# A graph and mixture-of-experts kernel: the row path of the first layer moved under the first buildings of the adjacency, and the second pass in products of 256 columns

**Profile.** One profiled execution on the slowest core, in us unless ns is written; L12 is line 12 of the kernel. 1 busy time (PEld: TensorE's weight loads), 2 busy tenths in 40 slices (PEclk: granted clock), 3 DMA queues, 4 the chain that ended last, 5 costly groups with the idle time before them and its releaser, 6 DMA issues. The chain is left out here.

```text
span 2301.0 us, 59490 instructions
## 1 busy us (share of the span) xinstructions
PE 1972.5 (86%) x25363; PEld 1877.2 (82%) x25363; DVE 1390.3 (60%) x2666; ACT 1027.3 (45%) x1908; POOL 391.5 (17%) x325
## 2 busy tenths in 40 slices
PE   0555179999999999759999999996999999999994
PEld 0444079999999999648999999986999999999994
DVE  7533299999999999524444444444444444445442
ACT  2432045555555555314343434343555555555552
POOL 1400210000000000002121212122423232232221
PEclk9995589999999999879999999997999999999997
DMA  7200435555555555699988888831423342332224
GB/s 223 66 0 1 141 140 248 233 226 240 251 242 226 232 247 248 229 369 400 378 329 328 330 327 331 327 145 46 101 44 80 74 87 44 82 78 46 42 46 134
DMA packets 108539, 423.58 MB, mean 184 GB/s; under 512 B 23482, under 2 KB 80330, under 8 KB 89294
## 3 DMA queue, kind: packets, MB, share of 16 engines
q1 hardware_dynamic: 74465, 365.61, 41.1%
q0 software_dynamic: 26432, 47.57, 9.5%
q10 hardware_dynamic: 7436, 7.37, 1.0%
HBM read 222.52 MB, written 204.38 MB: 186 GB/s over the span
## 5 line engine op out<-in xcount | busy, mean ns | idle before, releaser
L753 ACT ACTIVATE adj<-psum,evict_scale 128x784 f32<-128x784 f32 x392 | 337.4, 911 | 371.2 <-PE psum L792 370.7
L792 PE MATMUL psum<-key_weight,eq_low 128*128 128x98 f16 x6272 | 341.5, 212 | 30.4 <-DVE key_weight L685 30.4
L792 PEld LDWEIGHTS psum<-key_weight,eq_low 128*128 128x128 f16 x6272 | 314.7, 98 | 59.6 <-issue 42.6
L685 DVE TENSOR_TENSOR key_weight<-eq_high,weights 128x3136 f16<-128x3136 f16 x196 | 356.0, 1816 | 0.0
L915 PE MATMUL psum<-w_parts,h_parts_routed 128*128 128x256 f32 x2544 | 322.4, 287 | 15.9 <-DVE h_parts_routed L933 15.9
L915 PEld LDWEIGHTS psum<-w_parts,h_parts_routed 128*128 128x128 f32 x2544 | 312.6, 194 | 17.3 <-DVE h_parts_routed L933 17.3
L904 PE MATMUL psum<-x_parts_routed,w_parts 128*128 128x256 f32 x2544 | 316.7, 284 | 2.8 <-DVE x_parts_routed L1560 2.8
L904 PEld LDWEIGHTS psum<-x_parts_routed,w_parts 128*128 128x128 f32 x2544 | 311.6, 193 | 3.4 <-DVE x_parts_routed L1560 3.4
L804 PE MATMUL psum<-adj,g 128*64 128x128 f32 x4802 | 312.0, 275 | 0.4 <-ACT adj L753 0.4
L804 PEld LDWEIGHTS psum<-adj,g 128*64 128x64 f32 x4802 | 276.9, 137 | 6.8 <-ACT adj L753 0.6
L933 DVE TENSOR_TENSOR h_parts_routed<-gelu_out_routed,h_parts_routed 128x512 fp32r<-128x512 f32 x212 | 146.3, 692 | 218.9 <-ACT h_parts_routed L927 218.8
(11 more groups left out here) (278 smaller groups left out, 1996.0 us busy)
## 6 DMA issues: line engine op xcount, KB each, us to landing
adjacency<-adj SPq DMA_DIRECT2D x49, 3136.0 KB, 10.7
adj<-adjacency SPq DMA_DIRECT2D x49, 1600.0 KB, 10.3
adj<-adjacency SPq DMA_DIRECT2D x49, 1536.0 KB, 7.2
xin<-expert_rows SPq DMA_DIRECT2D x54, 260.0 KB
x_first<-in_x_dram ACTq DMA_DIRECT2D x4, 1536.0 KB, 20.6
x<-in_x_dram SPq DMA_DIRECT2D x24, 256.0 KB, 10.7
result_sums<-x SPq DMA_DIRECT2D x24, 256.0 KB, 3.2
raw_up<-in_L_ffn_W1p_dram POOLq DMA_DIRECT2D x6, 1024.0 KB, 5.4
```

The lines of the kernel that those rows point to most:

```text
L685: v.tensor_tensor(KW[b][:, :, :, :, :], eqhi[b][:, :, :, :].unsqueeze(1).broadcast_to([P, 4, g8, NB, 2]), w, ALU.mult).then_inc(s_key, 1)
L753: act.activation(o, sums_of.rearrange("p b (k h) -> p h b k", h=NB), ACT.Copy, scale=evs[:, :]).then_inc(s_ev, 1)
L792: last = pe.matmul(o, eqlo[b][:, q, :, r], KW[b][:, 2 * w:2 * w + 2, q, :, r], start=(w == 0), stop=(w == 1))
```

**Old kernel.**

| | us |
|---|---|
| median of 3 runs | 2304.59 (2299.53 to 2305.27) |
| the profiled execution, its own time | 2302.7 |
| span of its profile | 2301.0 |
| TensorE busy in the span | 1972.5 |
| VectorE busy in the span | 1390.3 |
| ScalarE busy in the span | 1027.3 |
| row path, first copy of a turned row to the end of the last | 80.09 to 213.07 |
| first building on VectorE | 222.72 |
| first unit of the first adjacency product of the second pass | near 1007 |

**Computes.**

```python
def gcn_conv(x, src, dst, ew, W, b):
    deg = jax.ops.segment_sum(ew, dst, num_segments=N)
    dis = jnp.where(deg > 0, jax.lax.rsqrt(jnp.maximum(deg, 1e-12)), 0.0)
    norm = dis[src] * ew * dis[dst]
    h = x @ W
    out = jax.ops.segment_sum(norm[:, None] * h[src], dst, num_segments=N)
    return out + b

# _L0_gnn_ref, on layernorm(x): N = 6250, 200000 sorted edges and N self loops, W1 256x64, W2 64x32
h = jax.nn.relu(gcn_conv(x, src, dst, ew, W1, b1))
z = jax.nn.relu(gcn_conv(h, src, dst, ew, W2, b2))
d = jax.nn.relu(z @ Wd1 + bd1)
x_hat = jax.nn.sigmoid(d @ Wd2 + bd2)
# then x = x + x_hat; x = x + ffn(layernorm(x)): a shared FFN (256-1024-256) and the best 2 of 8 experts of the same size
```

**Patch.** In the first stage, the seven batches of windows run one after the other and the layer-norm statistics of the rows are taken between them; x is loaded after the records are stored, to another place. The normalisation, transposition and product of the rows leave this stage for the dense stage, where they go in 25 pairs of tiles between the first 8 buildings. The scaling by the degree moves into ScalarE's copy of the product, the powers of -1/2 go from GpSimd to a chain of small VectorE instructions, and what a missed edge adds is scaled when it is taken. The first pass multiplies two tiles behind the building instead of one. In the second pass both tiles of a unit are multiplied in one run of products of 256 columns at the head of the unit, from one buffer of two tiles that is loaded in quarters, and the folding, scaling and ReLU behind it take both tiles at once; the product that stood between the logits and the counting of slots is gone from there.

```diff
+        def root(v, link, y, x, t):
+
+            link(v.tensor_scalar(y.bitcast(i32), x.bitcast(i32), 1, None, ALU.logical_shift_right))
+            link(v.tensor_scalar(y.bitcast(i32), y.bitcast(i32), -1.0, float(0x5f3759df), ALU.mult, ALU.add))
+            for k in range(3):
+                link(v.scalar_tensor_tensor(out=t, in0=y, scalar=-0.5, in1=x, op0=ALU.mult, op1=ALU.mult))
+                link(v.tensor_tensor(t, t, y, ALU.mult))
+                link(v.scalar_tensor_tensor(out=y, in0=t, scalar=1.5, in1=y, op0=ALU.add, op1=ALU.mult))
+
+        XA = 42
+        xa = Region(at_z, at_g1).tile("x_first", [P, XA, D])
+        late = Region(at_a2, at_end)
+        xb = late.tile("x_last", [P, NB - XA, D])
+
+        def x_of(t):
+            return xa[:, t, :] if t < XA else xb[:, t - XA, :]
 
...
+                for k, (a, b) in enumerate(xpart[:-1]):
+                    sp.dma_start(xa[:, a:b, :], x[a * P:b * P, :].rearrange("(b p) d -> p b d", p=P)).then_inc(s_x[k], 16)
+                sp.wait_ge(s_xpad, 1)
+                sp.dma_start(xb[:, 0:NB - 1 - XA, :], x[XA * P:(NB - 1) * P, :].rearrange("(b p) d -> p b d", p=P)).then_inc(s_x[4], 16)
+                sp.dma_start(xb[0:LASTB, NB - 1 - XA, :], x[(NB - 1) * P:N, :]).then_inc(s_x[4], 16)
                 sp.wait_ge(s_wpad, 1)
...
                 def split(b, c0, n):
                     s = b % 2
-                    act.wait_ge(s_dd, b + 1)
-                    act.activation(cov[s][:, 0:n, :], dd[s][:, 0:n, :], ACT.Square, bias=consts[:, 0:1]).then_inc(s_ach, 1)
+                    act.wait_ge(s_g[b], 16 * n)
+                    for c in range(n):
+                        last = act.activation(cov[s][:, c, :], G[:, c0 + c, :, 1], ACT.Square, bias=middle[:, c0 + c:c0 + c + 1])
...
+                act.wait_ge(s_mid, 1)
                 act.wait_ge(s_scale, 1)
-                for b, c0, n in batches[:3]:
+                for b, c0, n in batches:
                     split(b, c0, n)
-                    copy_keys(b, c0, n)
-                act.wait_ge(s_nm, 1)
-                for t in range(NB):
-                    normalise(t)
-                    if t >= 1:
-                        act.wait_ge(s_h, t)
-                        act.activation(g1[:, t - 1, :], hbank[(t - 1) % 2][:, 0:H], ACT.Copy).then_inc(s_hcopy, 1)
-                    if t % 10 == 9 and t // 10 + 3 < NBATCH:
-                        split(*batches[t // 10 + 3])
-                        copy_keys(*batches[t // 10 + 3])
-                act.wait_ge(s_h, NB)
-                act.activation(g1[:, NB - 1, :], hbank[(NB - 1) % 2][:, 0:H], ACT.Copy).then_inc(s_hcopy, 1)
-                act.wait_ge(s_ta, 3 * NBATCH)
+                    if b >= 1:
+                        copy_keys(*batches[b - 1])
+                copy_keys(*batches[-1])
                 act.wait_ge(s_cov, NBATCH)
...
+                def moments_of(k):
+                    a, b = moments[k]
+                    for j, (p, q) in enumerate(xpart):
+                        if p < b and a < q:
+                            v.wait_ge(s_x[j], 16 if j < 4 else 32)
+                    for t in range(a, b):
+                        last = v.bn_stats(stat[:, t, :], x_of(t))
+                    link(last)
+                    for t in range(a, b):
+                        last = v.bn_aggr(mv[:, t, :], stat[:, t, :])
+                    return last
 
                 def own(b, c0, n):
                     s = b % 2
                     v.wait_ge(s_g[b], 16 * n)
-                    if b >= 2:
-                        v.wait_ge(s_cov, b - 1)
-                        v.wait_ge(s_tr, 6 * (b - 1))
-                    v.tensor_tensor(dd[s][:, 0:n, :], G[:, c0:c0 + n, :, 1], twoc[:, c0:c0 + n].unsqueeze(2).broadcast_to([P, n, P]),
-                                    ALU.subtract).then_inc(s_dd, 1)
-                    v.wait_ge(s_dd, b + 1)
-                    for q in range(2):
-                        last = v.scalar_tensor_tensor(out=wp[s][:, q, 0:n, :], in0=dd[s][:, 0:n, :], scalar=float(q), in1=G[:, c0:c0 + n, :, 2],
-                                                      op0=ALU.is_equal, op1=ALU.mult)
+                    for c in range(c0, c0 + n):
+                        for q in range(2):
...
+                for b, c0, n in batches:
+                    own(b, c0, n)
+                    last = moments_of(b)
+                    rest(b, c0, n)
+                    if b >= 1:
+                        copy_part(*batches[b - 1])
+                copy_part(*batches[-1])
+                link(v.tensor_scalar(tmp[:, :], mv[:, :, 1], EPS, None, ALU.add))
+                root(v, link, rstd[:, :], tmp[:, :], nmr[:, :])
+                v.scalar_tensor_tensor(out=nmr[:, :], in0=mv[:, :, 0], scalar=-1.0, in1=rstd[:, :], op0=ALU.mult, op1=ALU.mult)
                 v.wait_ge(s_cntp, 1)
                 link(v.tensor_reduce(cnt[:, 0:1], bank[0][:, 0:NBATCH], AX.X, ALU.add))
...
             block = c.enter_context(nc.Block())
+            row_bytes, wide_at = D * 4, at_g - at_z
+            under = [t for t in range(XA) if (t + 1) * row_bytes > wide_at and t * row_bytes < wide_at + NB * P * 4]
+            zone_t = [t for t in range(XA) if t * row_bytes < wide_at and t not in under]
+            order = under + zone_t + [t for t in range(NB) if t not in under + zone_t]
+            pairs_of = [order[k:k + 2] for k in range(0, NB, 2)]
+            NPAIR = len(pairs_of)
+            UNDER = -(-len(under) // 2)
+            ZONED = -(-(len(under) + len(zone_t)) // 2)
+            AHEAD = 2
+            EARLY = AHEAD * GPT
+            first_of = [k * NPAIR // EARLY for k in range(EARLY + 1)]
+
+            def early_pairs(g):
+                return range(first_of[g], first_of[g + 1])
+
+            def pair_of(u):
+
+                return u % 2 if u < 2 * EARLY else (u - 2 * EARLY) % 3
+
+            def free_after(u):
+
+                for w in range(u - 1, max(-1, u - 4), -1):
...
+                def copy_x(k):
+                    w = P * len(pairs_of[k])
+                    v.wait_ge(s_t, k + 1)
+                    if k >= 2:
+                        v.wait_ge(s_h, k - 1)
+                    v.tensor_copy(xt[:, k % 2, :, 0:w], bank[4 + k % 2].rearrange("p (k c) -> p k c", k=KD)[:, :, 0:w]).then_inc(s_xt, 1)
...
+                v.tensor_scalar(dis[:, :], degc[:, :], 0.0, None, ALU.is_gt)
+                link(v.tensor_scalar(clipped[:, :], degc[:, :], 1e-12, None, ALU.max))
+                root(v, link, tmp[:, :], clipped[:, :], guess[:, :])
+                v.tensor_tensor(dis[:, :], dis[:, :], tmp[:, :], ALU.mult).then_inc(s_g1, 1)
+                for gg in range(EARLY):
+                    if gg >= 1:
+                        build(gg)
+                    for k in early_pairs(gg):
+                        copy_x(k)
+
...
-                        build(t * GPT + g, g % 2)
-                        if g == 0 and t >= 2:
-                            post(t - 2)
-                post(NB - 2)
-                post(NB - 1)
+                        build(t * GPT + g)
+                        if g == 0 and t == AHEAD + 1:
+                            v.wait_ge(s_dw, 16)
+                            v.wait_ge(s_clear, 1)
+                            m1.onehots(v, take_missed)
+                        if g == 0 and t > AHEAD:
+                            post(t - AHEAD - 1)
+                for t in range(NB - AHEAD - 1, NB):
...
+                def normalise(k):
+                    if k >= 2:
+                        act.wait_ge(s_t, k - 1)
+                    for j, t in enumerate(pairs_of[k]):
+                        last = act.activation(xn[:, k % 2, j, :], x_of(t), ACT.Identity, bias=nmr[:, t:t + 1], scale=rstd[:, t:t + 1])
+                    last.then_inc(s_n, 1)
+
+                def keep(k):
+                    act.wait_ge(s_h, k + 1)
+                    if k == 0:
+                        act.wait_ge(s_g1, 1)
+                    for j, t in enumerate(pairs_of[k]):
+                        last = act.activation(g1[:, t, :], bank[6 + k % 2][:, j * H:(j + 1) * H], ACT.Copy, scale=dis[:, t:t + 1])
+                    last.then_inc(s_hcopy, 1)
...
                     act.activation(g2[:, t, :], bank[7][:, P:P + L], ACT.Copy, scale=dis[:, t:t + 1]).then_inc(s_g2, 1)
-                for t in range(NB):
+                normalise(0)
+                normalise(1)
+                for gg in range(EARLY):
+                    evict(2 * gg)
+                    evict(2 * gg + 1)
+                    if gg == 0:
+                        act.wait_ge(s_dt, 1)
+                        act.activation(disT[:, :], bank[7][0:NB, P:2 * P], ACT.Copy).then_inc(s_dr, 1)
+                    for k in early_pairs(gg):
+                        if k + 2 < NPAIR:
+                            normalise(k + 2)
+                        keep(k)
+                for t in range(AHEAD, NB):
                     for u in range(UPT):
```

(188 more changed lines are left out.)

426 lines of the change are left out of this document (149 added, 277 removed).

**Outcome.** Run time stayed within half a per cent, up by 0.27%.

The changed kernel took 2310.67 us (median of 7 runs, 2309.09 to 2312.38) against 2304.59 us before: a ratio of 1.0027 with a 95% interval of 1.0016 to 1.0038. Two large differences stand behind this small one, and the barriers between the stages separate them.

A forecast was written before the change was run, and what follows sets the result against it. Latency was taken to bound the kernel before the first pass, TensorE the second pass; a barrier separates them, so terms add: 2304.6 - 82 + 62, about 2285 us, range 2245 to 2325 us.

The forecast's parts named there:

- The gain in the prologue: Before the first pass: eight groups built at about 220 us against five at 299; with other terms, net gain about 82 us.
- The 7 us that running two tiles behind gives back: End of the first pass: multiplying two tiles behind the building returns about 7 us of the prologue's gain.
- the wider products gain nothing by themselves: Second pass: 98 products of 256 columns take about 5.4 us, what two runs of 2.7 us cost.
- the router's chain would leave a hole: Second pass: VectorE's chain behind the tanh ends the wait at 1222.35 either way, so moving the run leaves TensorE idle.
- The loss in the second pass: Second pass: the run moved to the unit's head costs 2.6 us there, about 62 us over 24 units.
- The slower way that I named: Prologue: row pairs need 3.5 us and more apiece, gain only 45 us, kernel 2322 us; slower by over 0.3%: 0.21.

**Why the prediction was wrong.**

The main cause of the measured outcome: a large gain and a slightly larger loss cancel. The rebuilt prologue, which is all that stands ahead of the steady run of buildings, gains 113 us: with it and the second pass of before, the kernel took 2191.98 us against 2305.39 us. The second pass loses 119.8 us, because the products moved to the head of a unit no longer fill TensorE's wait for the router's choice. A unit of two tiles pays 3.2 us for the new place and, in the mean, 2.2 us more because the granted clock falls in the idle hole that is left. With half of the wide products put back into that wait the kernel took 2188.08 us.

I forecast 2285 us from a gain of 82 and a loss of 62 us. Both signs were right, and so was the mechanism of each as far as it went, but both terms were too small, the gain by 32 us and the loss by 58; the difference turned a forecast gain into a small loss. That 2310.67 us still lies between the 2245 and 2325 us that I gave is luck in part, as two errors worked against each other.

**The gain in the prologue, forecast at 82 us, was 114.** I let the seven batches of windows last until 113 us; the first building started at 96.5 us. I allowed 95 us for the 25 pairs of rows under eight buildings, with TensorE still slow; they took 80.7 us (96.5 to 177.2), and TensorE was slow for a small part of them only: its granted clock was 1.00 up to 112.4 us and 0.89 in the mean from there on. For the missed edges, which came five buildings later, I allowed 12 us; they took 10.3 us (194.6 to 204.9). The three together took 187.5 us where I had 220: the error of this term. The 7 us that running two tiles behind gives back at the end of the pass were nearly right, 5.6 us in the trace (a lead of 119.8 us at the last building, 114.2 us at the second pass).

**That the wider products gain nothing by themselves held nearly.** I estimated 5.4 us for the 98 products of 256 columns, the time of two runs of 128 columns at 2.7 us. From its first product to the sums behind it the wide run took 5.63 us (1219.12 to 1224.75), and a narrow run 2.86 us (1218.31 to 1221.17), two of them 5.72. With half of the wide products back in the wait the second pass took 639.5 us, against 644.7 us for the old one behind the same prologue, and that gain includes a new place for the product that folds the sums.

**That the router's chain would leave a hole held exactly.** From the decoder to the count of slots TensorE took 5.89 us with a run of products in between and 5.90 us without it, and it idled 3.98 us there.

**The loss in the second pass, forecast at 62 us, is the step that failed.** I priced only the moved run, 2.6 us in each of 24 units. The head of a unit grew by 2.99 us, as the sums of the missed edges are made there for both tiles too, and the wider fold added 0.20 us. What I put at nothing, without a reason, is the clock: behind the hole TensorE started at 0.50 of its clock, and the counting and the products into the hidden layer took between 1.7 and 3.0 us more, 2.2 in the mean. Filling the hole with 30 useless products per unit removed that part alone: the clock stayed at 1.00, a steady unit took 25.93 us, and the kernel took 2261.78 us, 48.9 us less. So a unit went from 22.77 to 28.14 us, 5.4 us more in place of the 2.6 I forecast.

The trace of before had this price in it. As 49 tiles are an odd number, the last round of its second pass with adjacency products has one run of them and no second one to fill the wait, and TensorE's timeline there shows the hole and what follows it:

```profile
1541.06 0.61 PE L1154 MATMUL psum<-either,tri 128*128 128x16 f32 x2 [3.97 <-DVE counted L1332]
...
1541.93 8.56 PE L904 MATMUL psum<-x_parts_shared,w1s_parts 128*128 128x256 f32 x48
```

The same 48 products take 6.01 us in the units with the run, and 8.56 us behind 3.97 us of idle time, with a granted clock of 0.50 from 1541 to 1547 us. The rounds at the end of a pipeline show what a steady unit does without one of its parts; the prediction left them unused.

The Trainium skill has the rule on its page "TensorE: Matmul & The Clock Gate", Part 1, "What's actually happening": "the default state is throttled, and activity releases the throttle." These traces agree: 1.00 with the hole filled, 0.50 behind it when empty.

**The slower way that I named, pairs of rows that crawl, did not come.** They took 80.7 us for 25 pairs, 3.2 us each with the buildings counted in; I had put its price at 3.5 us and more.

**What to carry to other kernels.**

Before moving work of the busiest engine, look at what ends the wait behind its old place: if another engine's chain ends it at the same moment either way (here 5.89 and 5.90 us after the decoder), the work was free there and costs its full time in the new place. Then price the hole twice, once as lost cover and once as clock: here a hole of 4 us on TensorE made the work behind it 2.2 us longer in the mean, two fifths of the loss. And when a change has two parts with a barrier between them, time each part alone; here one part was worth 113 us, and the total, 6 us slower, hid it.

**What the runs showed of the hardware that was not expected.**

Useless work made a kernel faster: 30 products of 256 columns in each hole of 4 us kept the clock at 1.00 where it had been at 0.50 when TensorE started again, and took 43 us off the second pass.

In the kernel before, two VectorE instructions were several times slower while GpSimd worked. Timelines of GpSimd and of VectorE at the end of the old prologue:

```profile
282.40 14.87 POOL L742 TENSOR_TENSOR missed_first<-missed_first,dis_wide 64x3136 f32<-64x3136 f32 x2 [7.30 <-DVEq L722]
```

```profile
282.82 7.80 DVE L682 TENSOR_TENSOR eq_low<-iota,src_low 128x2048 f16<-128x2048 f16 x1
290.55 8.37 DVE L685 TENSOR_TENSOR key_weight<-eq_high,weights 128x3136 f16<-128x3136 f16 x1
```

While GpSimd scaled the missed edges, two instructions that otherwise take 1.21 and 1.78 us took 7.80 and 8.37 us, some 13 us of the old prologue. (A shorter one with two inputs, begun at 282.34 us, took its usual 0.57 us.) The change took that GpSimd work away, and the same instructions ran at 1.21 to 1.22 and 1.77 to 1.79 us in the new prologue. That GpSimd is the reason was not tried by itself. The Trainium skill, "GPSIMD Engine Reference", section 1 "Specifications", names the interface to SBUF as shared with VectorE, with contention for VectorE instructions of two SBUF inputs; both of these have two.
